# Decoder layer on one core: first-half query and key stacks in two units, key copies issued by ScalarE

### What is the reference?

```python
x = x + attn(layernorm(x))            # softmax(q k^T / 4 + mask) v, then w_out, b_out
x = x + xattn(layernorm(x), ctx)      # q, k, v by Wq, Wk, Wv; softmax; no output projection
x = x + ffn(layernorm(x))             # gelu(x T(W1)^T + b1) T(W2)^T + b2
# T(W): scale = max(mean|W|, 1e-8); clip(round(W / scale), -1, 1)
```

### Which lines change?

The first half's stacks are split into two units of two batches each, with tiles of their own. SyncE issues the query copies of both units; ScalarE issues the key copies of both, after the third part of block 3. A unit's copy moves half the bytes of a copy before, so there are 24 for the first half where there were 12. TensorE waits for unit 0 ahead of batch 0, and for unit 1 ahead of batch 2. The first two score groups of batch 0 go to banks 2 and 3; the wait for the cross weights (`wa_ok`) moves from ahead of all scores to group 2, and the clearing of the values bank and the wait for all remainders move behind the scores of batch 0.

The sums of the absolute FFN weights move from ScalarE to VectorE, one ahead of each remainder of blocks 4 to 7. GpSimd makes the third parts of blocks 4 to 7 ahead of the bias adds. The Newton steps of the second and third normalisation stand elsewhere.

```diff
 # SyncE
-            for h in range(HALVES):
-                for side in range(2):
-                    stack(h, side)
+            stack(0, 0)
+            stack(1, 0)
+            for side in range(2):
+                stack(2, side)
 # GpSimd
             for n in range(4):
                 third_part(n)
+            for n in range(4, 8):
+                third_part(n)
...
             for b in range(B):
                 pool.tensor_tensor(x_s[:, b, :], x_s[:, b, :], bout_s[:], ALU.add).then_inc(xb_ok, 1)
-            for n in range(4, 8):
-                third_part(n)
 # ScalarE
+            def key_stacks():
+                act.wait_ge(p3_ok, 4)
+                for a in range(2):
+                    for c, j in enumerate(K_PARTS):
+                        act.dma_start(k_st0[c:QK:COPIES, a].rearrange("p h t -> p (h t)"),
+                                      part0_s[:, 1, j, a].rearrange("p k t -> p (k t)")).then_inc(qk_ld[a], 16)
...
             rows_out(1)
+            key_stacks()
             first_part(4)
...
-            for i in range(2):
-                for k in range(KD):
-                    weight_sum(i, k)
 # VectorE
+            def weight_sum(i, k):
+                dve.wait_ge(ld_w[i], 16)
+                n = KD * F // 2
+                w = (w1_s, w2_s)[i]
+                dve.tensor_reduce(wsum[:, i, k:k + 1], w[:].rearrange("p a b -> p (a b)")[:, n * k:n * k + n],
+                                  AX.X, ALU.add, apply_absolute_value=True).then_inc(ws_ok, 1)
...
             for n in range(4, 8):
+                weight_sum(*divmod(n - 4, KD))
                 remainder(n)
...
             def a_slot(b):
                 row_max(b, 0)
+                if b == B - 2:
+                    root_guess(1, 0)
                 row_max(b, 1)
...
-                if b == B - 1:
-                    newton_step(1, 0, 0)
                 if b >= 2:
                     divide(b - 2)
+                if b == B - 2:
+                    newton_step(1, 0, 0)
+                if b == B - 1:
+                    newton_step(1, 0, 2)
                 row_max(b, 2)
-                if b == B - 1:
-                    newton_step(1, 0, 1)
                 if b >= 2:
                     heads_low(b - 2)
+                if b == B - 1:
+                    dve.wait_ge(root_ok, 10 * (HALVES + 1))
+                    norm_rows(0)
                 row_max(b, 3)
...
                 if b == B - 2:
-                    root_guess(1, 0)
-                if b == B - 1:
-                    newton_step(1, 0, 2)
-                    dve.wait_ge(root_ok, 10 * (HALVES + 1))
-                    norm_rows(0)
+                    newton_step(1, 0, 1)
...
             root_guess(2, 1)
+            ffn_hidden(0, 3)
             newton_step(2, 1, 0)
-            ffn_hidden(0, 3)
-            newton_step(2, 1, 1)
             ffn_high(0, 6)
             ffn_hidden(0, 5)
             ffn_hidden(0, 6)
+            newton_step(2, 1, 1)
             ffn_hidden(0, 7)
 # TensorE
             def score_bank(b, g):
-            return g % 2 if b else g
+            return g % 2 if b else (2, 3, 0, 1)[g]
...
-            clear_values_bank()
-            pe.wait_ge(r1_ok, 8)
...
             def scores(b, g):
-                if b == 1 and g < 2:
-                    pe.wait_ge(max_ok, g + 1)
-                elif b:
+                if b == 0:
+                    if g < 2:
+                        pe.wait_ge(r1_ok, 5 + g)
+                    else:
+                        pe.wait_ge(wa_ok, KD)
+                elif b == 1 and g < 2:
+                    pe.wait_ge(max_ok, g + 3)
+                else:
                     pe.wait_ge(max_ok, NG * b + g - 1)
...
                 if b == 0:
+                    clear_values_bank()
+                    pe.wait_ge(r1_ok, 8)
                     value_rows(B - 2)
                     value_rows(B - 1)
...
-            pe.wait_ge(wa_ok, KD)
-            pe.wait_ge(ovz_ok, 1)
             pe.wait_ge(vones_ok, 1)
             for b in range(B):
-                if b % HB == 0:
-                    pe.wait_ge(qk_ld[b // HB], 32 * COPIES)
+                if b in (0, 2, HB):
+                    pe.wait_ge(qk_ld[b // 2], 32 * COPIES)
                 if b == 1:
+                    pe.wait_ge(ovz_ok, 1)
                     pe.wait_ge(v_ok, B)
                 a_slot(b)
```

More of the change, by code:

```diff
@@ L46 @@
 HT = HB * S
+QT = HT // 2
 NG, GH = 4, 4
@@ L146, in build @@
             wh_s = sb("wh_s", [P, 3, KD, D], F32R, first)
-            part0_s = sb("part0_s", [P, 2, PARTS, KD, HT], BF16, first)
+            part0_s = sb("part0_s", [P, 2, PARTS, 2, KD, QT], BF16, first)
             rest_s = sb("rest_s", [P, 2, HT], F32, first)
@@ L156, in build @@
         with ExitStack() as early:
-            q_st = sb("q_st", [QK, HALVES, NH, HT], BF16, early)
-            k_st = sb("k_st", [QK, HALVES, NH, HT], BF16, early)
+            q_st0 = sb("q_st0", [QK, 2, NH, QT], BF16, early)
+            k_st0 = sb("k_st0", [QK, 2, NH, QT], BF16, early)
+            q_st1 = sb("q_st1", [QK, NH, HT], BF16, early)
+            k_st1 = sb("k_st1", [QK, NH, HT], BF16, early)
             with ExitStack() as proj:
@@ L168, in build, with part, quarters @@
         hl_s = sb("hl_s", [P, FB, T], F32R)
-        part_s = (part0_s, part1_s)
+        UNITS = ((0, 0), (0, 1), (1, None))
+        def part(n, j):
+            h, side, m = n // 4, n % 4 // 2, n % 2
+            if h == 0:
+                return part0_s[:, side, j, :, m, :]
+            return quarters(part1_s[:, side, j, m, :])
+        def quarters(ap):
+            return ap.rearrange("p (a t) -> p a t", a=2)
         banks = [bank(f"bank{i}") for i in range(8)]
@@ L187, in build @@
             "xnp_ok xnt_ok qkp_ok p1_ok r1_ok p2_ok p3_ok vp_ok v_ok xb_ok")
-        qk_ld = sems("qk_ld0 qk_ld1")
+        qk_ld = sems("qk_ld0 qk_ld1 qk_ld2")
         wa_p, wa_ok, ws_ok, wsp_ok, thr_sum, thr_mean, thr_ok, low_ok, tern_ok = sems(
@@ L268, in _, with stack @@
                 sp.dma_start(w[:].rearrange("p a b -> p (a b)"), src).then_inc(ld_w[i], 16)
-            def stack(h, side):
+            def stack(unit, side):
+                h, a = UNITS[unit]
                 sp.wait_ge(p3_ok, 4 * h + 2 * side + 2)
-                for c, part in enumerate((Q_PARTS, K_PARTS)[side]):
-                    sp.dma_start((q_st, k_st)[side][c:QK:COPIES, h].rearrange("p h t -> p (h t)"),
-                                 part_s[h][:, side, part].rearrange("p k t -> p (k t)")).then_inc(qk_ld[h], 16)
-            for h in range(HALVES):
-                for side in range(2):
-                    stack(h, side)
+                for c, j in enumerate((Q_PARTS, K_PARTS)[side]):
+                    if h == 0:
+                        dst, src = (q_st0, k_st0)[side][c:QK:COPIES, a], part0_s[:, side, j, a]
+                    else:
+                        dst, src = (q_st1, k_st1)[side][c:QK:COPIES], part1_s[:, side, j]
+                    sp.dma_start(dst.rearrange("p h t -> p (h t)"),
+                                 src.rearrange("p k t -> p (k t)")).then_inc(qk_ld[unit], 16)
+            stack(0, 0)
+            stack(1, 0)
+            for side in range(2):
+                stack(2, side)
             def ctx_cols_load(c):
@@ L328, in third_part @@
                 pool.wait_ge(p2_ok, n + 1)
-                pool.tensor_tensor(part_s[n // 4][:, n % 4 // 2, 2, n % 2, :], rest_s[:, n % 2],
-                                   part_s[n // 4][:, n % 4 // 2, 1, n % 2, :], ALU.subtract).then_inc(p3_ok, 1)
+                pool.tensor_tensor(part(n, 2), quarters(rest_s[:, n % 2]), part(n, 1), ALU.subtract).then_inc(p3_ok, 1)
             for c in range(4):
@@ L386, in first_part @@
                 act.wait_ge(qkp_ok, n + 1)
-                act.activation(part_s[n // 4][:, n % 4 // 2, 0, n % 2, :], banks[QK_BANK[n % 4]][:, 0:HT], ACT.Identity,
+                act.activation(part(n, 0), quarters(banks[QK_BANK[n % 4]][:, 0:HT]), ACT.Identity,
                                bias=bqk_s[:, n % 4:n % 4 + 1]).then_inc(p1_ok, 1)
@@ L391, in second_part @@
                 act.wait_ge(r1_ok, n + 1)
-                act.copy(part_s[n // 4][:, n % 4 // 2, 1, n % 2, :], rest_s[:, n % 2]).then_inc(p2_ok, 1)
+                act.copy(part(n, 1), quarters(rest_s[:, n % 2])).then_inc(p2_ok, 1)
             def weight_high(c):
@@ L428, in _ @@
             act.copy(wvt_h[:], wvt_s[:]).then_inc(woh_ok, 1)
[L430 to L437, removed]
             def shift_out(b):
@@ L636, in remainder @@
                 after(dve, p3_ok, n - 1)
-                dve.scalar_tensor_tensor(rest_s[:, n % 2], banks[QK_BANK[n % 4]][:, 0:HT],
-                                         bqk_s[:, n % 4:n % 4 + 1], part_s[n // 4][:, n % 4 // 2, 0, n % 2, :],
+                dve.scalar_tensor_tensor(quarters(rest_s[:, n % 2]), quarters(banks[QK_BANK[n % 4]][:, 0:HT]),
```

(23 more changed lines are left out.)

### What does the profiler show before the change?

The page is one execution under the profiler, slowest core; times in us unless marked ns, Lnnn a source line. Parts: engine busy times, 40 slices in busy tenths (PEclk is TensorE's granted clock), DMA queues, the critical chain, the costliest instruction groups (busy, mean ns, idle before and its releaser), DMA issues.

```text
span 171.6 us, 3864 instructions
## 1 busy us (share of the span) xinstructions
PE 156.7 (91%) x1457; PEld 129.8 (76%) x1457; DVE 107.6 (63%) x303; ACT 79.5 (46%) x175; POOL 66.0 (38%) x68
## 2 busy tenths in 40 slices
PE   7988989529999999999986999999999999899993
PEld 2446969429786878778865779888888997799993
DVE  0699973406656756757784437986688749946821
ACT  1215647691354443544444354444334988139400
POOL 3343599850009999999930000111111106000000
PEclk9999999975999999999999999999999999999999
DMA  5999579999939865333200000000000000010021
GB/s 139 312 370 372 212 177 219 225 216 221 223 74 301 204 207 152 130 133 133 125 9 0 4 0 0 0 6 0 0 0 2 4 0 0 4 37 26 17 83 54
DMA packets 9050, 18.82 MB, mean 110 GB/s; under 512 B 1572, under 2 KB 5988, under 8 KB 8776
## 3 DMA queue, kind: packets, MB, share of 16 engines
q1 hardware_dynamic: 8296, 17.61, 37.4%
q10 hardware_dynamic: 704, 0.90, 1.9%
q0 software_dynamic: 32, 0.07, 0.1%
HBM read 12.15 MB, written 0.92 MB: 76 GB/s over the span
## 4 chain that ended last, share of the span: by engine, by line
PE 68%; DVE 15%; DMA 8%; SPq 4%; ACT 2%; issue 2%; POOL 1%; DVEq 0%
PE bank L938 10%; PE bank L954 9%; PE bank L1024 9%; PE bank L1223 8%; PE bank L1165 6%; PE bank L1208 6%; DMA k_st<-part_s 5%; PE bank L1056 5%; SPq L273 4%; PE bank L1046 4%; PE bank L1035 3%; DMA x_s<-x 3%; PE bank L1064 2%; DVE stats L593 2%; PE bank L1071 2%
## 5 line engine op out<-in xcount | busy, mean ns | idle before, releaser
L454 ACT ACTIVATE pt_s<-bank 112x448 f32<-112x448 f32 x32 | 17.3, 545 | 23.3 <-PE bank L1046 23.2
L715 DVE TENSOR_REDUCE nmax<-bank 112x4 f32<-112x448 f32 x32 | 19.3, 620 | 9.2 <-PE bank L1035 8.8
L371 POOL TENSOR_TENSOR x_s<-x_s,b_s 112x256 f32<-112x256 f32 x8 | 5.8, 727 | 44.9 <-DVE x_s L794 44.9
L1024 PE MATMUL bank<-k_st,q_st 96*112 96x112 bf16 x128 | 13.3, 230 | 4.9 <-DMA k_st<-part_s 4.5
L1024 PEld LDWEIGHTS bank<-k_st,q_st 96*112 96x112 bf16 x128 | 10.6, 140 | 8.1 <-issue 5.9
L593 DVE BATCH_NORM_STATS2 stats<-x_s 112x6 f32<-112x256 f32 x24 | 9.6, 421 | 6.2 <-DMA x_s<-x 5.6
L1056 PE MATMUL bank<-pt_s,v_s 112*17 112x112 f32 x256 | 12.4, 265 | 0.7
L313 POOL TENSOR_SCALAR low_s<-w_s,thr 128x512 f32<-128x512 f32 x8 | 12.5, 1564 | 0.2 <-POOL thr L357 0.2
L314 POOL TENSOR_SCALAR w_s<-w_s,thr 128x512 f32<-128x512 f32 x8 | 12.5, 1565 | 0.0
L1165 PE MATMUL bank<-p2t_s,ctx_r 125*128 125x112 f32 x96 | 12.0, 275 | 0.0
L1024 PE MATMUL bank<-q_st,k_st 96*112 96x112 bf16 x128 | 11.8, 215 | 0.0
(11 more groups left out here) (120 smaller groups left out, 371.3 us busy)
## 6 DMA issues: line engine op xcount, KB each, us to landing
ctx_t<-ctx_cols SPq DMA_DIRECT2D x4, 750.0 KB, 18.7
ctx_r<-ctx_rows SPq DMA_DIRECT2D x4, 750.0 KB
q_st<-part_s SPq DMA_DIRECT2D x12, 224.0 KB, 5.8
k_st<-part_s SPq DMA_DIRECT2D x12, 224.0 KB, 8.6
w_s<-w_t SPq DMA_DIRECT2D x2, 1024.0 KB, 10.9
x_s<-x SPq DMA_DIRECT2D x2, 448.0 KB, 6.1
out<-x_s SPq DMA_DIRECT2D x8, 112.0 KB, 1.8
wqkv_s<-w_qkv ACTq DMA_DIRECT2D x3, 256.0 KB, 7.1
```

Of the source, the lines that this page charges most:

```text
L454: act.activation(pt_s[:, g % 2, :, :], banks[2 + g % 2][0:S, 0:GH * S].rearrange("p (h s) -> p h s", h=GH), ACT.Exp, scale=DH ** -0.5).the ...
L715: dve.tensor_reduce(nmax[:, b % 2, GH * g:GH * g + GH], banks[score_bank(b, g)][0:S, 0:GH * S].rearrange("p (h s) -> p h s", h=GH), AX.X, ...
L1024: pe.matmul(banks[bank][0:S, S * i:S * i + S], left[:, half, GH * g + i, toks], right[:, half, GH * g + i, toks], start=(i == 0), stop=False)
```

### How long did it take before?

| | before |
|---|---|
| median of 3 runs | 173.26 us (173.09 to 173.75) |
| profiled execution | 173.35 us |
| its span in the profile | 171.6 us |
| TensorE matmul busy | 156.7 us (91%) |
| VectorE busy | 107.6 us (63%) |
| ScalarE busy | 79.5 us (46%) |
| GpSimd busy | 66.0 us (38%) |
| chain that ended last: TensorE / VectorE / DMA | 68% / 15% / 8% |

### What did the forecast say?

The prediction took TensorE to set the pace from the first scores on, so a moved start moves the end one for one. It summed 173.26 + 1.4 - 1.4 - 0.5 = 172.8 us, range 170.4 to 175.4.

### Faster or slower?

The kernel now needs 0.73% more time.

The changed kernel takes 174.23 us (median of 20 runs, 173.86 to 176.88) against 173.07 us before (median of 20 runs of the same comparison, 172.51 to 174.12): ratio 1.0073, 95% interval 1.0048 to 1.0098. It is slower by 1.2 us by the medians, by 1.3 us by the ratio.

The account below looks back on a forecast made before the run.

Parts of the forecast that it names:

- The start: Up to batch 0's score groups: ScalarE's twelve issues delay the cross weights to 40 to 41; loses about 1.4 us.
- the seam: From self to cross attention: Newton steps leave the way of batch 7's division and the first normalised row; gains about 1.4 us.
- The FFN: Hidden block 6: second Newton step no longer ahead of the cast, now ahead of the last low part; gains 0.5 us.

### Why was the prediction wrong?

**The main cause.** The changed kernel is slower because ScalarE now issues twelve key copies, 7.95 us of issuing, ahead of the second half's projection and of the cross weights, for which TensorE then waits; the moved Newton chains, which were to pay this back with 1.9 us, give about 0.5 us. With the twelve copies issued by SyncE, and all else as changed, the kernel took 165.31 us: 0.9528 of the kernel before (0.9501 to 0.9555), where the changed kernel took 174.23 us, 1.0073 (1.0048 to 1.0098). With the chains alone moved in the kernel before it took 0.9972 (0.9954 to 0.9991), 0.5 us less.

**The start: right in mechanism, and about in size.** The prediction said that ScalarE is held from 23.9 to 31.7 us, that the cross weights come out at 40 to 41, and that the start loses 1.4 us. The trace has ScalarE issuing from 23.62 for 7.95 us, the weights copied at 38.62, score group 2 at 39.32 after a wait of 3.67 us, and batch 1 1.17 us later than before, counted from the first query copy. That the size came out so near 1.4 is in part luck: score group 2 started only 0.74 us later than before (18.21 against 17.47 us after the first query copy), where the prediction had 1.2 to 2.2, and another 0.43 us went between group 2 and batch 1, a stretch that now also holds the clearing of the values bank and that the prediction did not price. Part of the loss is the weight sums on VectorE: with them alone back on ScalarE the kernel took 173.23 us, 1.0 us less than the changed one. With the chains put back and the start's changes kept, the kernel took 1.0112 of the time before (1.0058 to 1.0166), 1.9 us more; but TensorE's low-clock stretch at the start was longer there, and its one run with the changed kernel's usual mean clock (0.98) took 174.22 us.

**After the change the stacks were not the limit.** The prediction had unit 0 land at 34 to 36 us. With ScalarE's issues the first scores ran at 33.12, released by a remainder on VectorE that had itself waited for ScalarE, so unit 0 had landed by then; with all copies on SyncE they ran at 31.84 without a wait. The half units do what the split is for, since before the scores waited until 37.53; but TensorE's waits ahead of batch 0's score groups, 1.35 + 1.07 + 3.67 = 6.09 us, all for the chain of parts, remainders and weight sums that starts when ScalarE has issued, are longer than the 4.52 us for the stacks before. The copies cost ScalarE 7.95 / 12 = 0.66 us each. The Trainium skill (DMA: Bandwidth & Descriptors, section "Issuing engines are not separate DMA queues") says that issuing from several engines saves only the sequencer's time, usually small beside the transfer. The trace agrees that a second queue brought no speed: a key copy landed 3.8 us after its issue (median) with two queues issuing, and 2.3 us with SyncE alone. One issue is small beside the 3.8 us too, about a sixth; but the issues add up on the engine that makes them, and twelve in a row are 7.95 us in which ScalarE computes nothing.

**Why taking 7.95 us off ScalarE gave 8.9.** Counted from the first query copy, the cross weights come 17.51 - 10.93 = 6.58 us earlier with the copies on SyncE. It is less than 7.95 because ScalarE then waits 1.69 us for TensorE ahead of the same work. Another 5.20 - 3.19 = 2.01 us come in the main from the clock, between score group 2 and batch 1: after TensorE's waits in the changed kernel its granted clock averages 0.58 from 33 to 44 us, with stretches at the lower of its two levels (1.2 GHz), where four score matmuls take 0.59 us; with the copies on SyncE it stays at 1.00 (2.4 GHz), and four take 0.37.

**The step that failed: the seam.** The prediction took 1.4 us for the Newton steps moved off the way of batch 7's division (a wait of 0.58) and of the first normalised row (1.25). These waits did go. But the prediction asked only what the steps leave, and not what the root guess meets where it was put: between the first two row maxima of batch slot 6, ahead of that slot's division. There TensorE had nothing to spare, and it waited 1.47 us for the division when the chains alone were moved. Net, the stretch from slot 6's transposes of the values to those of the first normalised row went from 14.34 to 14.01 us: 0.33 us instead of 1.4. In the changed kernel the new wait is 1.50 us, and in the one execution that was traced TensorE's clock was low behind it (0.76 from 79 to 86 us), which the median does not show.

**Why the guess was so dear.** The guess is four aggregates and two instructions of four elements a partition, and hardly looks like 1.5 us. With the chains alone moved, beside GpSimd's work on the FFN weights, the two VectorE instructions behind the means took 0.64 and 0.62 us. In the kernel with all copies on SyncE they took 0.62 and 0.17 and the wait was 1.00 us; with GpSimd made idle from there on they took 0.21 and 0.17, and the wait was 0.58 us. That last kernel took 165.21 us against 165.31, so what this share is worth in time was not resolved. The Trainium skill (SBUF — State Buffer, section "Who interferes with whom") says that VectorE instructions of certain forms and GpSimd lock each other out of a shared port for a whole instruction. The rows agree that the two hinder each other, for these instructions and not for the four aggregates ahead of them (0.37 us beside GpSimd in slot 6, and 0.37 at 109.59 us in the kernel before, where it was idle). The rows at the end of this document bear on how long it lasts; that the lock lasts a whole instruction they do not prove, since the profile's GpSimd spans are rough.

**The FFN: a loss of 0.28 us in the place of a gain of 0.5.** The prediction took 0.5 us for the second Newton step, which no longer stands ahead of the cast of hidden block 6 (`hh_s`). TensorE's wait of 0.88 us for that cast did go. But the last low part (`hl_s`), which TensorE needs as well, comes behind the Newton step that was moved there, and TensorE waits 0.63 us for it; the cast itself took 0.91 us in a stretch where GpSimd was at work, and 0.38 before. With the chains alone moved, the kernel took 79.89 us from the first normalised row to its end, 79.61 before.

**The sum.** Predicted: +1.4 - 1.4 - 0.5 = -0.5 us. The stretches of the traces give +1.17 - 0.33 + 0.28 = +1.1 us, and the runs +1.2 us by the medians. That they agree so well is more than the traces can promise: each is one execution, and how long TensorE's clock is low differs from run to run: with the chains put back the runs went from 174.22 us at a mean clock of 0.98 to 176.16 us at 0.961. For the same reason it stays open how much of the 0.5 us of the chains alone is theirs, since their two stretches give 0.33 - 0.28, next to nothing.

### What carries over to other kernels?

A DMA issued by a compute engine costs that engine its issue time, as ScalarE paid here: count the issues, multiply by what one takes in the trace, and look for what stands behind them in the engine's program. Moving a chain of small instructions off one critical place puts it into another: price it where it lands, with the neighbours that run beside it there. And where TensorE waits for some microseconds, add to the wait what the work behind it costs at the lower clock.

### What did the runs show of the hardware?

A copy's issue takes the same time on SyncE and ScalarE, and does not shrink with the copy: 4.00 / 6 = 0.67 us for copies of 224 KB on SyncE before, 7.95 / 12 = 0.66 us for copies of 112 KB on ScalarE after, 3.81 / 6 = 0.64 us for the same copies on SyncE. Cutting each transfer in two doubled the issue time.

A VectorE instruction of four elements a partition, the first of a Newton step, took 0.15 us with GpSimd idle (at 90.58 us in the changed kernel) and up to 1.17 us beside it:

```profile
87.28 1.28 POOL L335 TENSOR_TENSOR w_r<-w_s,low_s 128x512 fp32r<-128x512 f32 x1
87.41 1.17 DVE L630 TENSOR_TENSOR tmp<-root 112x4 f32<-112x4 f32 x1
```

It ended at 88.58, GpSimd's instruction at 88.56. Two others ended as closely behind a GpSimd tensor_tensor: one of 0.68 us at 87.53 behind 87.51 in the kernel before, one of 1.14 us at 145.41 behind 145.40 there. Beside a GpSimd tensor_scalar the first of a step took 0.15 us (at 85.22 in the kernel before) or 0.47 us (at 81.42 in the changed kernel). What decides between them was not tested.
